# A Performer stage whose queries and keys are projected in token order on two column halves and then transposed

## What was changed

Queries and keys of the 64 rows are now projected in token order. The 64 rows are held in the array, the weight matrix is streamed (512 columns), queries go to output partitions 0 to 63 and keys to 64 to 127 of bank 0. ScalarE copies the bank with the scale into `ctxv`; four transposes put it into bank 3, and ScalarE and VectorE each copy one head parity of the blocks into `qk_t`, keys first. GpSimd clears `qk_t`, right after the attention of the sublayer before, ahead of that sublayer's last inverse square root. VectorE squares `ctxv` (512 columns) and reduces it to eight sums per row (`perf_sums`); four small products turn these into the layout of the bias. The values' projection is split around the transposes, the query products follow the key products directly, and the convolution is split around the two steps of the key maximum. The tables in `STEPS` are renumbered to match (not shown), and `perf_sums` is a new 128 by 8 tile.

```diff
...
@@ -312,6 +314,12 @@
         peer_down = slot("peer_tables")[:, 0:CH * PICKS].rearrange("p (c n) -> p c n", c=CH)
         peer_up = slot("peer_tables")[:, CH * PICKS:CH * PICKS + 2 * D].rearrange("p (c n) -> p c n", c=2)
 
+
+        def perf_block(w, a):
+
+            r = slice(DH * a, DH * a + DH)
+            return (qk_t[r, CH * w:CH * w + CH, PERF_N * a:PERF_N * (a + 1)],
+                    ps[r, 3, :].rearrange("p (g w n) -> p g w n", g=CH, w=2)[:, :, w, :])
 
         heads_v = v[:, :].rearrange("p (h e) -> p h e", h=H)
         pair_v = v[:, :].rearrange("p (g a e) -> p g a e", g=4, a=2)
...
@@ -568,6 +576,8 @@
 
             pool.wait_ge(*at("gcn_deg_ready", 1))
             pool.tensor_tensor(dis_col[:], deg_col[:], minus_half[:, 0:1], ALU.pow).then_inc(sig("gcn_dis_ready"), 1)
+            pool.wait_ge(*at("gqa_attended", 1))
+            pool.memset(qk_t[:], 0.0).then_inc(sig("perf_blocks_cleared"), 1)
             layer_norm_rstd(2)
             batch_norm_rstd(0)
             batch_norm_rstd(1)
...
@@ -696,6 +706,12 @@
 
             layer_norm_t(2)
+            act.wait_ge(*at("perf_qk_projected", 1))
+            nc.scalar.mul(ctxv[:], bank(0), DH ** -0.25).then_inc(sig("perf_qk_ready"), 1)
+            act.wait_ge(*at("perf_blocks_cleared", 1))
+            act.wait_ge(*at("perf_qk_transposed", 1))
+            for w in (1, 0):
+                nc.scalar.copy(*perf_block(w, 0)).then_inc(sig("perf_t_ready_act"), 1)
             act.wait_ge(*at("perf_v_projected", 1))
             act.wait_ge(*at("v_cleared", 1))
             for a in range(2):
...
@@ -1108,34 +1124,48 @@
             pe.wait_ge(*at("y_t_ready", 3))
             pe.wait_ge(*at("x_updated", 2))
             weights("perf_wq")
-            project_t(0, y_t, matrix("perf_wq"))
             weights("perf_wk")
-            project_t(3, y_t, matrix("perf_wk")).then_inc(sig("perf_qk_projected"), 1)
+            for c in range(CH):
+                for w, name in enumerate(("perf_wq", "perf_wk")):
+                    last = pe.matmul(ps[DH * w:DH * w + DH, 0, :], y_t[:, c, 0:PERF_N], matrix(name)[:, c, :],
+                                     start=(c == 0), stop=(c == CH - 1))
+            last.then_inc(sig("perf_qk_projected"), 1)
             pe.wait_ge(*at("perf_rows_ready", 1))
             weights("perf_wv")
-            project(1, x1_t, matrix("perf_wv")).then_inc(sig("perf_v_projected"), 1)
-            pe.wait_ge(*at("perf_t_ready", 1))
+            project_term(1, x1_t, matrix("perf_wv"), 0)
+            project_term(1, x1_t, matrix("perf_wv"), 1)
+            pe.wait_ge(*at("perf_qk_ready", 1))
+            transpose_rows(3, ctxv).then_inc(sig("perf_qk_transposed"), 1)
+            project_term(1, x1_t, matrix("perf_wv"), 2)
+            project_term(1, x1_t, matrix("perf_wv"), 3).then_inc(sig("perf_v_projected"), 1)
             pe.wait_ge(*at("params_landed", 48))
             def performer_products(w):
+                pe.wait_ge(*at("perf_t_ready", 2 - w))
+                pe.wait_ge(*at("perf_t_ready_act", 2 - w))
                 for g in range(4):
                     last = pe.matmul(ps[:, 4 + 2 * w + g // 2, (g % 2) * PERF_M:(g % 2 + 1) * PERF_M],
                                      qk_t[:, 4 * w + g, :], proj_t[:], start=True, stop=True)
                 last.then_inc(sig("perf_k_products" if w else "perf_q_products"), 1)
 
             performer_products(1)
-            pe.wait_ge(*at("perf_sq_ready", 1))
-            for s in range(8):
-                last = pe.matmul(ps[:, 0, s:s + 1], prob[:, s, :], ones[:, 0:1], start=True, stop=True)
+            performer_products(0)
+            for w in range(2):
+                rows = slice(DH * w, DH * w + DH)
+                for a in range(2):
+                    last = pe.matmul(ps[DH * a:DH * a + DH, 2 * w, 0:4], ident[rows, rows],
+                                     perf_sums[rows, :].rearrange("p (g a) -> p a g", a=2)[:, a, :], start=True, stop=True)
             last.then_inc(sig("perf_diag_summed"), 1)
+            pe.wait_ge(*at("bn_out_ready", CH))
+            weights("conv")
+            project_term(3, z_t, matrix("conv"), 0)
             pe.wait_ge(*at("perf_kmax_ready", 1))
             pe.transpose(ps[0:4, 2, P:2 * P], small[:, 4:8], ident[:]).then_inc(sig("perf_kmax_transposed"), 1)
-            performer_products(0)
+            project_term(3, z_t, matrix("conv"), 1)
             pe.wait_ge(*at("perf_kmax_rows_ready", 1))
             pe.matmul(ps[:, 2, 2 * P:2 * P + 4], perf_r[:].rearrange("g a n -> g (a n)"), ident[0:4, 0:4],
                       start=True, stop=True).then_inc(sig("perf_kmax_spread"), 1)
-            pe.wait_ge(*at("bn_out_ready", CH))
-            weights("conv")
-            project(3, z_t, matrix("conv")).then_inc(sig("conv_h_projected"), 1)
+            project_term(3, z_t, matrix("conv"), 2)
+            project_term(3, z_t, matrix("conv"), 3).then_inc(sig("conv_h_projected"), 1)
             pe.wait_ge(*at("perf_features_ready", 1))
             pe.wait_ge(*at("perf_v_ready", 1))
             pair = 2 * (DH + 1)
...
@@ -1801,24 +1831,22 @@
             last.then_inc(sig("v_cleared"), 1)
             residual_norm(2, 0, residual_halves((2, 3)), residual_halves((2, 3)))
 
-            dve.memset(qk_t[:], 0.0)
             dve.wait_ge(*at("y_t_ready", 3))
             dve.tensor_copy(x1_t[:].rearrange("p c (a n) -> p c a n", a=2),
                             y_t[:, :, 0:PERF_N].unsqueeze(2).broadcast_to([P, CH, 2, PERF_N])).then_inc(sig("perf_rows_ready"), 1)
             dve.wait_ge(*at("params_landed", 48))
             node_statistics(y_t)
             batch_norm(0, y_t, N1G, N1B)
-            dve.wait_ge(*at("perf_qk_projected", 1))
-            for a in range(2):
-                r = slice(DH * a, DH * a + DH)
-                for w in range(2):
-                    last = dve.tensor_scalar(qk_t[r, CH * w:CH * w + CH, PERF_N * a:PERF_N * (a + 1)],
-                                             ps[r, 3 * w, :].rearrange("p (s n) -> p s n", s=CH)[:, :, 0:PERF_N],
-                                             DH ** -0.25, None, ALU.mult)
-                last.then_inc(sig("perf_t_scaled"), 1)
-            settle()
-            dve.memset(small[:, 3:4], 0.0).then_inc(sig("perf_t_ready"), 1)
-            dve.tensor_tensor(prob[:], qk_t[:], qk_t[:], ALU.mult).then_inc(sig("perf_sq_ready"), 1)
+            dve.wait_ge(*at("perf_qk_ready", 1))
+            squares = prob_store[:, 0:D]
+            dve.tensor_tensor(squares, ctxv[:], ctxv[:], ALU.mult)
+            settle()
+            dve.tensor_reduce(perf_sums[:], squares.rearrange("p (h d) -> p h d", h=H), AX.X, ALU.add) \
+                .then_inc(sig("perf_sq_ready"), 1)
+            dve.wait_ge(*at("perf_blocks_cleared", 1))
+            dve.wait_ge(*at("perf_qk_transposed", 1))
+            for w in (1, 0):
+                dve.tensor_copy(*perf_block(w, 1)).then_inc(sig("perf_t_ready"), 1)
             def row_maxima(out, w):
                 dve.tensor_reduce(out, ps[:, 4 + 2 * w:6 + 2 * w, :].rearrange("p b (g m) -> p (b g) m", m=PERF_M),
                                   AX.X, ALU.max).then_inc(sig("perf_kmax_ready" if w else "perf_qmax_ready"), 1)
...
@@ -1833,7 +1861,7 @@
             dve.wait_ge(*at("perf_kmax_spread", 1))
             dve.tensor_copy(small[:, 12:16], ps[:, 2, 2 * P:2 * P + 4])
             settle()
-            dve.scalar_tensor_tensor(small[:, 20:24], ps[:, 0, 4:8], -0.5, small[:, 12:16], ALU.mult, ALU.subtract) \
+            dve.scalar_tensor_tensor(small[:, 20:24], ps[:, 2, 0:4], -0.5, small[:, 12:16], ALU.mult, ALU.subtract) \
                 .then_inc(sig("perf_bias_ready1"), 1)
             dve.wait_ge(*at("perf_q_products", 1))
             row_maxima(small[:, 8:12], 0)
```

More of the change, by code:

```diff
@@ L90 @@
                          ("gqa_ctx_t_ready", 1)],
-    "gps_tensor_steps": [("perf_qk_projected", 1), ("perf_v_projected", 1), ("perf_k_products", 1), ("perf_diag_summed", 1),
-                         ("perf_kmax_transposed", 1), ("perf_q_products", 1), ("perf_kmax_spread", 1), ("conv_h_projected", 1),
+    "gps_tensor_steps": [("perf_qk_projected", 1), ("perf_qk_transposed", 1), ("perf_v_projected", 1), ("perf_k_products", 1),
+                         ("perf_q_products", 1), ("perf_diag_summed", 1), ("perf_kmax_transposed", 1),
+                         ("perf_kmax_spread", 1), ("conv_h_projected", 1),
                          ("perf_kv_done", 1), ("perf_q_transposed", 1), ("conv_mixed", 1), ("perf_attended", 1),
                          ("perf_ctx_transposed", 1), ("perf_o_projected", 2)],
-    "gps_vector_steps": [("perf_rows_ready", 1), ("perf_t_scaled", 2), ("perf_t_ready", 1), ("perf_sq_ready", 1),
+    "gps_vector_steps": [("perf_rows_ready", 1), ("perf_sq_ready", 1), ("perf_t_ready", 2),
                          ("perf_kmax_ready", 1), ("perf_kmax_rows_ready", 1), ("perf_bias_ready1", 1),
@@ L98 @@
```

(3 more changed lines are left out.)

## The computation

```
q, k, v = heads(h_dense, Wq), heads(h_dense, Wk), heads(h_dense, Wv)   # 8 heads of 64
def phi(t, is_query):
    t = t * 64 ** -0.25
    u = einsum('bhnd,md->bhnm', t, proj)                # 256 features
    diag = 0.5 * sum(t * t, axis=-1)                    # half the squared norm
    m_ = max over features (query), over rows and features (key)
    return exp(u - diag - m_) / sqrt(256) + 1e-6
qf, kf = phi(q, True), phi(k, False)
kv = einsum('bhnm,bhnd->bhmd', kf, v)
attn = qf @ kv / (qf @ sum(kf)) @ Wo
out = batchnorm(relu(mean_of_neighbours(batchnorm(h)) @ W_conv + b_conv) + attn + h)
```

## The kernel as it stood

| what | value |
|---|---|
| time, median of 3 runs | 486.59 us (485.69 to 488.09) |
| the profiled execution | 490.96 us, of which 489.2 us are the span of the trace |
| TensorE busy (matmul) | 439.7 us, 90% of the span |
| VectorE, ScalarE, GpSimd busy | 241.9, 134.7, 40.8 us |
| mean granted TensorE clock | 0.961 of full speed |
| HBM read | 107.71 MB, 221 GB/s over the span |
| chain that ended last | TensorE 56%, DMA issue (SPq) 14%, VectorE 10%, DMA 9% |

### Its profile

How to read it: one execution, slowest core, us unless ns; L and a number is a source line. 1 busy time by engine, 2 the same in 40 slices (tenths; PEclk the granted TensorE clock), 3 DMA queues, 4 the chain that set the end, 5 groups by cost and what they waited for, 6 DMA issues and landing times.

```text
span 489.2 us, 7799 instructions
## 1 busy us (share of the span) xinstructions
PE 439.7 (90%) x2880; PEld 338.8 (69%) x2880; DVE 241.9 (49%) x682; ACT 134.7 (28%) x386; POOL 40.8 (8%) x71
## 2 busy tenths in 40 slices
PE   7987999993468989999999999999999998998497
PEld 7687686883057779797887877966977993442292
DVE  5652455457994252657575476566533522220212
ACT  2312302303021101355443453543112331120211
POOL 3000010011130011010101101101020000000000
PEclk9998999997578999999999999999999999999799
DMA  8999379922002202748696693737000699999900
GB/s 309 408 381 423 108 287 390 389 94 86 1 1 86 87 2 74 270 173 311 228 393 227 260 370 125 279 125 318 30 2 0 240 361 413 422 419 333 385 27 21
DMA packets 18176, 108.37 MB, mean 222 GB/s; under 512 B 3274, under 2 KB 5194, under 8 KB 7266
## 3 DMA queue, kind: packets, MB, share of 16 engines
q1 hardware_dynamic: 17858, 107.96, 58.0%
q10 hardware_dynamic: 288, 0.02, 0.0%
HBM read 107.71 MB, written 0.26 MB: 221 GB/s over the span
## 4 chain that ended last, share of the span: by engine, by line
PE 56%; SPq 14%; DVE 10%; DMA 9%; issue 6%; POOL 2%; ACT 2%; DVEq 1%; ACTq 0%; POOLq 0%
PE ps L921 8%; SPq L390 7%; PE ps L933 7%; PE ps L1290 6%; PE ps L1299 6%; DMA erows<-in_l_brow 6%; PE ps L1331 6%; DMA ew<-in_gqa_wk 3%; PE ps L1471 2%; PE ps L944 2%; PE ps L963 2%; PE ps L1347 2%; PE ps L953 2%; SPq L412 2%; PE ps L1352 1%
## 5 line engine op out<-in xcount | busy, mean ns | idle before, releaser
L909 PE MATMUL ps<-ident 128*128 128x128 f32 x372 | 49.8, 290 | 2.7 <-POOL ident L546 2.7
L909 PEld LDWEIGHTS ps<-ident 128*128 128x128 f32 x372 | 47.4, 204 | 4.7 <-POOL ident L546 2.7
L921 PE MATMUL ps<-ew,y_t 128*128 128x512 f32 x72 | 33.0, 595 | 0.0
L1299 PE MATMUL ps<-y_t,ew 128*128 128x128 f32 x256 | 32.5, 277 | 0.0
L1290 PE MATMUL ps<-y_t,ew 128*128 128x128 f32 x256 | 31.9, 278 | 0.5 <-ACT y_t L646 0.5
L1290 PEld LDWEIGHTS ps<-y_t,ew 128*128 128x128 f32 x256 | 30.2, 192 | 2.2 <-issue 1.0
L1299 PEld LDWEIGHTS ps<-y_t,ew 128*128 128x128 f32 x256 | 30.1, 192 | 1.0 <-issue 1.0
L933 PEld LDWEIGHTS ps<-y_t,ew 128*128 128x128 f32 x256 | 29.0, 192 | 1.4 <-issue 1.4
L933 PE MATMUL ps<-y_t,ew 128*128 128x128 f32 x256 | 29.3, 275 | 0.0
L1331 PE MATMUL ps<-ew,ctx_t 128*128 128x256 f32 x128 | 29.1, 380 | 0.0
L656 ACT ACTIVATE prob_store<-ps,nmax_s 128x128 f32<-128x128 f32 x72 | 25.4, 384 | 12.8 <-DVE nmax_s L1659 12.8
(11 more groups left out here) (443 smaller groups left out, 766.5 us busy)
## 6 DMA issues: line engine op xcount, KB each, us to landing
ew<-in_l_w SPq DMA_DIRECT2D x20, 1024.0 KB, 25.8
ew<-in_l_wqk SPq DMA_DIRECT2D x8, 2048.0 KB, 8.4
dense<-in_l_w SPq DMA_DIRECT2D x12, 1024.0 KB, 25.4
erows<-in_l_rows SPq DMA_DIRECT2D x8, 1280.0 KB, 9.8
ew<-in_l_wv SPq DMA_DIRECT2D x8, 1024.0 KB, 7.1
ew<-in_l_wo SPq DMA_DIRECT2D x8, 1024.0 KB, 6.4
ew<-in_gqa_wq SPq DMA_DIRECT2D x3, 1024.0 KB, 19.4
ew<-in_gqa_wk SPq DMA_DIRECT2D x3, 1024.0 KB, 10.1
```

What stands on the lines that cost most here:

```text
L909: pe.matmul(ps[:, b, 3 * P:4 * P], ident[:], ident[:], start=True, stop=True)
L921: return pe.matmul(bank(b), in_t[:, c, :], w[:, c, :], start=(c == 0), stop=(c == CH - 1))
L1299: last = pe.matmul(ps[:, 1, m * P:(m + 1) * P], l2_wqk(u)[:, c, (CH + m) * P:(CH + m + 1) * P], y_t[:, c, :], start=(c == 0), stop=(c == C ...
```

## Forecast, written ahead of the run

TensorE was taken as the limit throughout the stage. Minus 3.83, plus 0.44, minus 1.19, plus 1.0 made minus 3.6, taken as 3.5: from 486.6 to 483.1 us, range 481.5 to 485.6.

## Measured

New time over old: 0.9948, so faster.

The changed kernel takes 484.87 us (median of 21 runs, 481.68 to 487.05) against 487.0 for the kernel before in the same session (485.15 to 490.8): a ratio of 0.9948, 95% interval 0.993 to 0.9966. That is 2.5 us off, 1.7 to 3.4 by the interval: faster, by just about the bound that was set for telling it from no change, and inside the forecast range.

The account below looks back on a forecast made before the run.

Parts of the forecast that it names:

- the forecast's own range: Whole time from 482.0 us (no wait ahead of `kv`) to 484.4 us (sums at 0.84, VectorE and releases late).
- hidden loads: Rival at the projections: weight loads not hidden, sixteen times 0.136 is 2.2 us, 1.3 us gain remains, 485.3; chance 0.03.
- a lost gain: Rival: gain does not arrive, as a later stage waits or the chain to `kv` is longer; 484.5 to 486.6; chance 0.08.
- projections: Query and key projections on TensorE: eight products in pairs on column halves take 3.58 us instead of 7.41, minus 3.83.
- transposes: Four transposes added on TensorE between the second and third term of the values' projection: plus 0.44 us.
- diagonal sums: TensorE's sums of squares: eight records of 64 by 64 instead of sixteen, 0.49 us instead of 1.68, minus 1.19.
- wait ahead of `kv`: TensorE idles before `kv` because only 1.82 us of convolution stand behind the spreading product: plus 1.0 us.
- `kv` itself: First weight load of `kv`, exposed by the new wait: the sum of minus 3.6 us was taken as 3.5.
- The late stage's row of the same form: Eight products in sixteen records of a late stage, 3.58 us at full clock, taken as the new projections' time.
- the first rival: At the projections: halves run one after the other, 6.88 us against 3.58, 0.2 to 0.3 us gain, 486.3; chance 0.05.
- The steps costed at nothing: GpSimd's memset, VectorE's squares and sums, the block copies and the key maximum's steps: all hidden, no cost.
- the slower rival: Clock falls after the idleness ahead of `kv`: up to 7.3 us more at 1.2 GHz, 490.4; chance 0.04.

Follow-up runs that it names:

- e5: Changed kernel with both projections on the same column half, the keys in another bank; keys differ from the reference; 485.96 us in one run.
- e3: Changed kernel with the squared norms of the kernel before, sixteen records with a column of ones; 484.81 us, 0.9986 of the kernel before.
- e1: Changed kernel with the key maximum's transpose and the spreading product each one convolution quarter earlier; 482.32 us, 0.9926 of the kernel before.
- e6: Changed kernel with the four transposes and their wait behind all four terms of the values' projection; 483.95 us in one run.
- e4: Changed kernel with the memset of `qk_t` back on VectorE instead of GpSimd; 483.77 us, 0.9931 of the kernel before.
- c0: The kernel before, profiled once more with no edit; 486.28 us in one run.
- e2: Changed kernel with the order of the eight projections changed, all four for the queries, then all four for the keys; 485.24 us, 0.999 of the kernel before.

## Afterwards

### Why the prediction was right

The forecast was minus 3.5 us, 483.1; the stage gave minus 3.2 and the two measurements minus 2.5 and 3.3. Faster by over 0.5% had the largest chance, and the first measurement lies at that bound. Its 484.87 us is above the forecast's own range, which ended at 484.4; it is inside the stated one, whose upper part was there for hidden loads and a lost gain, neither of which came. That is luck: the kernel before was 0.4 us slower in that session, and whole times scatter by more than the rest of the difference. By its steps, with the distance to `kv` going from 20.05 to 16.56:

| step | forecast | measured | from |
|---|---|---|---|
| projections | −3.83 | −3.76 | 3.65 for 7.41 |
| transposes | +0.44 | +0.44 | L1012 |
| values' projection, in two parts | 0 | +0.19 | 1.91 + 1.72 for 3.44 |
| diagonal sums | −1.19 | −1.45 | 0.23 for 1.68 |
| convolution, in two parts | 0 | +0.18 | 1.91 + 1.90 for 3.63 |
| wait ahead of `kv` | +1.0 | +0.91 | idle before L1174 |
| sum to `kv` | −3.6 | −3.49 | |
| `kv` itself | +0.1 | +0.27 | 2.06 for 1.79 |
| stage | −3.5 | −3.21 | 37.90 for 41.11 |

- *The projections* were right in size and in reason. The late stage's row of the same form was the right one to take. e5 shows that the overlap earns 3.43 us and the other way of streaming 0.33, close to the 3.30 and 0.53 that the first rival's numbers imply. (That rival's text calls 3.58 the saving; it is the length of the projections, and the saving was 3.5.)
- *The weight loads* stayed hidden, as the earlier trace rows had it. The line's own rows of the changed kernel:

```profile
L1130 PEld LDWEIGHTS ps<-dense,y_t x16: 133/137/137, 65.9 to 68.5; 128*64 128x64 f32 x16
```

  Sixteen loads of 137 ns stand within 3.65 us, and successive pairs are 0.43 us apart, as one full product's record takes alone (3.44 by 8). The rival in which these loads add to the streams, sixteen times 0.137 or 2.2 us as an estimate, did not come. By the rule of the Trainium skill (TensorE: Matmul & The Clock Gate, Part 3, "What overlaps and what doesn't"), that a weight load overlaps products in flight only when the row groups differ, they would have added up; for two column halves over all 128 rows the measurement decides against it.
- *The sums* were mis-sized. The step that failed is "the nearest row is the transposing product on 64 by 64": those have 64 streamed columns, these have 4, and they go to four quadrants of the array where those keep to two. Which of the two differences counts was not tried. Eight records took 0.23, under both of my ends (0.49 and 0.84). e3 confirms the term: 1.45 us of sums, 1.36 of stage.
- *The splits* were overlooked. A run of 128 by 128 products took 0.19 us more behind the column halves (1.91 for 1.72) and behind the quadrants (1.05 for 0.86). The earlier trace rows had the like, in the convolution's 3.63 behind the spreading product against the values' 3.44; I cut the 3.63 into even quarters and gave the new places nothing. The change adds two of them, 0.37 in all.
- *The wait ahead of `kv`* came as worked out: 2.81 us from the spreading product to `kv` against 2.77 and 0.05. e1 shows that it is a matter of order alone, as it disappears without any work being removed.
- *`kv`'s first weights* cost 0.27 where I allowed 0.1. They are the scaled features that the wait is for, so their load cannot start early. The first loads, before and after:

```profile
86.09 0.19 PEld L1144 LDWEIGHTS ps<-v,big 128*128 128x128 f32 x1 [0.24 <-DVE big L1845]
```

```profile
82.44 1.86 PEld L1174 LDWEIGHTS ps<-v,big 128*128 128x128 f32 x16 [1.73 <-DVE big L1873]
```

  Before, it began 0.6 us ahead of the turn of `kv` at 86.68; now load and product begin together. e6 has the same with the key products, 0.24.
- *The steps costed at nothing* hold: GpSimd's memset (e4), VectorE's squares and blocks, which were 1.2 us early where I had 0.4 (0.6 by the first weight load), and the key maximum. e6 shows how thin that cover is: without the two value terms it would be 0.87 us.
- *The clock* did not fall in the stage, neither before the wait nor behind it (1.00 from 65.88 to 82.44 and from 82.44 to 91.79), so the slower rival had no ground. (Its price was high as well: of the 7.3 us TensorE's work has some 5.6.) Nor did the gain get lost later: PEER takes 48.58 in c0 and 48.57 in both profiles of the changed kernel, the stretch behind it 220.64 to 220.66, and the rest scatters without siding with either.

The errors of the sum are +0.07 at the projections, +0.37 at the splits, −0.26 at the sums, −0.09 at the wait and +0.17 at `kv`. They partly cancel and leave +0.26 of 3.5, so its closeness is partly luck.

### What to carry to other kernels

Where two products use half of the array's columns each, issue them in alternation: here, adjacent, they took the time of one, and in two blocks they overlapped only at the seam. Rank a change of a stage by the stage's own length between two fixed rows of the trace, which repeats to 0.02 us here, while the whole time scatters by several. And when a bottleneck engine is relieved, look for the chain on the other engines that it used to cover: start that chain one step earlier, as e1 does, and the wait that took the saving's place goes as well.

### What was not expected of the hardware

- TensorE paired records of the two column halves that did not stand side by side in the program: with the halves in turn (e2) the keys' first four records ran beside the queries' last four, and 5.42 us were needed for 12 steps. That these were keys and queries follows from the order of the program, not from the trace. Four records is what this case shows; how far it would look with other forms was not tried.
- Four products of 64 by 64 with 4 streamed columns, eight records over the four quadrants, took 0.23 us together, less than one record of a 128-row product of 512 columns (0.43).
- A return to 128 by 128 products cost 0.19 us behind the column halves, behind one half alone (e5), behind the quadrants and behind the 4-row spreading product, but not behind every small form: two products behind the transpose onto 4 columns (L1162) took their plain 0.86. In e1, where that transpose follows the quadrants, it took 0.20 for 0.11 and the products behind it again 0.86. The cause was not tried.
- More products in an idle stretch raised the granted clock of PEER from 0.82 to 0.96 and gave no time back, while at 0.79 and 0.73 it took 0.4 to 1.9 us longer. That VectorE, busy 36.5 of 47 us in both, sets its pace at the higher clocks is argued from these rows and not tried by itself.
